# Local attention and feed-forward of two layers: loops on the engines replaced by straight-line programs with constant waits

## The edit

The loop over layers becomes a loop of the program that writes the kernel, so that each layer has code of its own, with buffers named for the layer. The loops of the engines inside become a run over all slots, so every wait has a constant and every slice of the stream a fixed address. The marks (`settle`) of both stages are gone, except those in the helper of the layer norm. The second layer no longer loads the first layer's attention weights at its end.

```diff
-            with nc.Fori(0, DEPTH) as L:
-                local_attention(nc, L, sb, ps, steps, sems_a, env)
-                feed_forward(nc, L, sb, ps, steps, sems_f, env)
+            for L in range(DEPTH):
+                def sbl(name, *shape, **where):
+                    return sb(f"{name}_{L}", *shape, **where)
+
+                def psl(name, *shape):
+                    return ps(f"{name}_{L}", *shape)
+                local_attention(nc, L, sbl, psl, steps, sems_a, env)
+                feed_forward(nc, L, sbl, psl, steps, sems_f, env)
...
-            def one(b, t, n=None):
-                has = lambda k: n is None or 0 <= n - k < NT
+            def one(b, t, n):
+                has = lambda k: 0 <= n - k < NT
                 slot(b, t, lambda k: num(*back(b, t, k, TB)) if k <= TB else num(*back(b - 1, t, k - TB, TB)), has)
-            for t in range(TB):
-                one(0, t, t)
-            with eng.Fori(1, NB) as b:
-                for t in range(TB):
-                    one(b, t)
-            for t in range(LAST):
-                one(NB, t, NT + t)
+            for n in range(NT + LAST):
+                one(n // TB, n % TB, n)
...
                             if has(2):
                                 pe.wait_ge(q["rot"].sem, q["rot"].at(item(2), k + 1))
                                 pe.wait_ge(q["sq"].sem, q["sq"].at(item(2), k + 1))
-                                settle(pe, ready)
...
                         if has(3):
                             pe.wait_ge(q["ex"].sem, q["ex"].at(item(3)))
-                            settle(pe, ready)
...
                         pe.wait_ge(q["ek"].sem, q["ek"].at(item(2)))
-                        settle(pe, ready)
...
         def run(eng, slot):
-            def one(g, u, n=None):
-                has = lambda k: n is None or 0 <= n - k < NB
-                slot(g * 2 + u, u, has)
-            for n in range(2):
-                one(0, n, n)
-            with eng.Fori(1, NB // 2) as g:
-                for u in range(2):
-                    one(g, u)
-            for n in range(2):
-                one(NB // 2, n, NB + n)
+            for n in range(NB + 2):
+                slot(n, n % 2, lambda k: 0 <= n - k < NB)
...
-                env["load_attention"](sp, env["DEPTH"] - 1 - L)
-                sp.wait_ge(env["sems_a"]["w_in"].sem, (L + 2) * (16 * 8))
-                settle(sp, ready)
+                if L + 1 < env["DEPTH"]:
+                    env["load_attention"](sp, L + 1)
+                    sp.wait_ge(env["sems_a"]["w_in"].sem, (L + 2) * (16 * 8))
...
-                        pool.tensor_tensor(XB[u][:, :, :], S[:, bass.ds(b * TB, TB), :],
+                        pool.tensor_tensor(XB[u][:, :, :], S[:, b * TB:(b + 1) * TB, :],
```

More of the change, by code:

```diff
@@ L546, in slot @@
                             pool.wait_ge(q["hps"].sem, q["hps"].at(item(2)))
-                        settle(pool, ready)
                         pool.tensor_copy(xst[t % 2][:, :], S[:, b * TB + t, :]).then_inc(q["xst"].sem, 1)
@@ L712, in slot @@
                                 act.wait_ge(q["pt"].sem, q["pt"].at(item(3), k + 1))
-                            settle(act, ready)
                             for j in range(4 * k, 4 * k + 4):
@@ L869, in slot @@
                             pe.wait_ge(q["hb"].sem, q["hb"].at(n - 1))
-                        pe.matmul(SH[:, :, :], shiftm[:, 0, :], S[:, bass.ds(b * TB, TB), HALF:D],
+                        pe.matmul(SH[:, :, :], shiftm[:, 0, :], S[:, b * TB:(b + 1) * TB, HALF:D],
                                   start=True, stop=False, skip_group_check=True)
-                        pe.matmul(SH[:, 1:TB, :], shiftm[:, 1, :], S[:, bass.ds(b * TB, TB - 1), HALF:D],
+                        pe.matmul(SH[:, 1:TB, :], shiftm[:, 1, :], S[:, b * TB:(b + 1) * TB - 1, HALF:D],
                                   start=False, stop=True, skip_group_check=True).then_inc(q["sh"].sem, 1)
@@ L947, in slot @@
                         dve.wait_ge(q["xb"].sem, q["xb"].at(n - 2))
-                        dve.tensor_tensor(S[:, bass.ds((b - 2) * TB, TB), :], OB[:, :, :], XB[u][:, :, :], ALU.add)\
+                        dve.tensor_tensor(S[:, (b - 2) * TB:(b - 1) * TB, :], OB[:, :, :], XB[u][:, :, :], ALU.add)\
                             .then_inc(q["upd"].sem, 1)
```

## The computation

```
h = shift_token(x)
q, k, v = split(h @ wqkv)
q, k = rotary_xpos(l2norm(q) * q_scale, l2norm(k) * k_scale)
o = local_attention(q, k, v)          # each window sees itself and the one before
x = x + o @ wo
h = layernorm(shift_token(x)) * ln_g + ln_b
a, g = split(h @ w1 + b1)
x = x + (a * gelu(g)) @ w2 + b2
```

## Baseline

| what | value |
|---|---|
| median of 3 runs | 2910.81 us (2910.63 to 2914.46) |
| profiled execution, its own time | 2906.92 us |
| its span in the trace | 2905.2 us, 69005 instructions |
| mean granted TensorE clock | 0.936 |
| TensorE busy | 2555.1 us, 88% |
| VectorE busy | 2188.3 us, 75% |
| ScalarE busy | 1747.0 us, 60% |
| GpSimd busy | 1310.3 us, 45% |
| packets on the two instruction queues (q8, q14) | 37 of 0.61 MB together, 68 of 0.56 MB together |

### One profiled run, no edit

How to read it: one execution, slowest core, us unless ns; L and a number is a source line. 1 busy time by engine, 2 the same in 40 slices (tenths; PEclk the granted TensorE clock), 3 DMA queues, 4 the chain that set the end, 5 groups by cost and what they waited for, 6 DMA issues and landing times. The chain is left out here.

```text
span 2905.2 us, 69005 instructions
## 1 busy us (share of the span) xinstructions
PE 2555.1 (88%) x21568; PEld 1587.8 (55%) x21568; DVE 2188.3 (75%) x5988; ACT 1747.0 (60%) x4075; POOL 1310.3 (45%) x1427
## 2 busy tenths in 40 slices
PE   5699999998998999999989656999999996888786
PEld 2366666665655666666656433455555543444443
DVE  7777778776757787777857665888888873888887
ACT  7777777775436777777744355466666664343433
POOL 6656655563216556665522443233333332333323
PEclk8899999999999999999999877899999997788888
DMA  3111111111001111111100033222222210000000
GB/s 115 31 27 29 29 29 28 27 29 32 0 7 32 29 27 28 29 29 29 28 22 0 0 93 121 60 66 66 66 65 65 65 40 1 8 12 8 11 8 15
DMA packets 66233, 102.42 MB, mean 35 GB/s; under 512 B 16404, under 2 KB 42576, under 8 KB 61392
## 3 DMA queue, kind: packets, MB, share of 16 engines
q1 hardware_dynamic: 65088, 100.73, 13.2%
q10 hardware_dynamic: 1040, 0.52, 0.1%
HBM read 49.58 MB, written 16.78 MB: 23 GB/s over the span
## 5 line engine op out<-in xcount | busy, mean ns | idle before, releaser
L553 POOL TENSOR_TENSOR rot_a<-rot_a,rot_b 128x512 f32<-128x512 f32 x256 | 326.2, 1274 | 452.9 <-DVE rot_b L741 452.9
L1456 DVE TENSOR_REDUCE maxima<-scores_a 128x1 f32<-128x512 f32 (+3 forms) x1024 | 430.1, 482 | 74.6 <-PE scores_a L1356 70.2
L1436 ACT ACTIVATE probs_t<-scores_b 128x1024 f32<-128x1024 f32 x256 | 261.4, 1021 | 229.5 <-PE scores_b L1403 229.4
L557 POOL TENSOR_TENSOR rnorm<-sumsq,mhalf 128x16 f32<-128x16 f32 x128 | 372.6, 2911 | 15.2
L1338 POOL TENSOR_SCALAR_AFFINE_SELECT probs_t<-probs_t 128x384 f32<-128x384 f32 (+1 forms) x512 | 195.8, 406 | 400.8 <-ACT probs_t L1438 400.8
L715 ACT ACTIVATE probs<-scores_ps,score_neg_max 128x128 f32<-128x128 f32 x1024 | 277.9, 383 | 79.0 <-DVE score_neg_max L760 79.0
L576 PE MATMUL qk_ps<-wq,ht 128*128 128x512 f32 x512 | 259.5, 630 | 10.9 <-issue 5.9
L760 DVE TENSOR_REDUCE score_neg_max<-scores_ps 128x8 f32<-128x1024 f32 x128 | 156.7, 1224 | 132.0 <-PE scores_ps L633 131.8
L1354 PE MATMUL scores_a<-k_stack,q_stack 96*128 96x512 bf16 (+3 forms) x1024 | 245.1, 311 | 8.4 <-PEq L1040 6.7
L1654 PE MATMUL experts<-w_routed,u_t 128*128 128x512 f32 x384 | 211.5, 680 | 9.6 <-DVE acc L1806 9.6
L590 PE MATMUL ring<-ident,qk_normed 128*128 128x128 f32 x1024 | 157.1, 276 | 48.1 <-ACT v L677 42.7
(11 more groups left out here) (196 smaller groups left out, 6087.4 us busy)
## 6 DMA issues: line engine op xcount, KB each, us to landing
vx<-v SPq DMA_DIRECT2D x256, 130.0 KB, 2.3
q_stack<-qk_split SPq DMA_DIRECT2D x96, 192.0 KB
k_stack<-qk_split SPq DMA_DIRECT2D x96, 192.0 KB
qk_split<-qk_parts SPq DMA_DIRECT2D x16, 768.0 KB, 3.7
out_dram<-out SPq DMA_DIRECT2D x16, 256.0 KB, 2.3
wq<-in_L_ffn_wqkv SPq DMA_DIRECT2D x3, 768.0 KB, 4.5
q_stack<-neg_max_parts SPq DMA_DIRECT2D x96, 8.0 KB, 2.3
w_routed<-in_L_ffn_Wr SPq DMA_DIRECT2D x1, 1024.0 KB, 5.5
```

Source lines behind the costliest of these rows:

```text
L553: pool.tensor_tensor(A1[:, io], A1[:, io], A2[:, io], ALU.add).then_inc(q["radd"].sem, 1)
L557: pool.tensor_tensor(rn[:, :], ss[:, :], mhalf[:, :], ALU.pow).then_inc(q["rn"].sem, 1)
L1436: act.activation(PT[u][c][:, 0:1024], B[:, 0:1024], ACT.Exp).then_inc(ex.sem, 1)
L1456: last = dve.tensor_reduce(MX[g][:, hh % GH, i:i + 1], A[:, OFF[i]:OFF[i] + (i + 1) * P], AX, ALU.max)
```

## Timing with the edit

New time over old: 0.9938, so faster.

The changed kernel took 2893.93 us (median of 4 runs, 2892.6 to 2895.64), the kernel before beside it 2911.48 us (2910.63 to 2914.46): ratio 0.9938, 95% interval [0.9921, 0.9955], a gain of 17.5 us where 26 were forecast. The two profiled executions differ by less, 2905.2 against 2891.5 us of span: the one before lay near the lower end of that kernel's runs, which reach from 2905.8 to 2916.9 us in this study. In these two traces the difference falls as follows; a stage is counted from its first matmul to the next stage's, the feed-forwards end at the start of their last update of the stream, and the experts begin at the first expert product.

A forecast was written before the change was run, and what follows sets the result against it. The prediction took TensorE to bound the rewritten stretch. It summed 8 us for attention jumps, 5 for the layer loop and 13 for marks and registers to 26 us, giving about 2885 us, between 2858 and 2911 us 8 times in 10.

The forecast's parts named there:

- Jumps of the attention loop: Local attention, inner loop's jump back: some 0.27 us each, 15 jumps in two layers, 8 us to be gained.
- Jump of the layer loop: TensorE's first transpose of the second layer, idle 4.96 us: 4 us gone, and 1 us more where the layer loop ends.
- Marks and registers ahead of TensorE's waits: TensorE's tiles, three marked places each: an estimated 0.1 us a tile, 128 tiles, 13 us to be gained.
- The feed-forward can give back next to nothing: Feed-forward items: TensorE busy 119.77 of 120 us and no work taken away, so next to nothing to gain.
- The rival, fetching of straight code: All engines: never-fetched code stalls TensorE 0.5 us a tile, adding 64 us, about 2949 us; slower by over 0.2%: 0.13.
- What the forecast set against this rival: Causal attention: TensorE's program, said to have no loop, stays busy 147.34 of 150 us at a similar rate of matmuls.

## Review

### Why the time fell by 17.5 us and not by 26

The change made the kernel faster, 2893.93 against 2911.48 us (ratio 0.9938, interval [0.9921, 0.9955]), and the main cause is feed-forward, whose item of one sequence fell from 9.37 to 9.03 us: with layers and feed-forward alone written out, and attention left in its loop, the kernel took 2894.01 us, 15.4 less than the kernel before beside it; with the layer loop alone written out it took 2905.79 us, 3.6 less. The forecast of 2885 us had the direction and, within its range of 2858 to 2911 us, the time, but its largest term was wrong and the largest real one was missing. That it still came within 9 us is in part luck: 13 us counted for marks that cost nothing stand against 9.5 us that feed-forward gave and the forecast put at nothing.

- **Jumps of the attention loop: right in kind.** The forecast took 0.27 us a jump and 8 us in all. In the trace of the kernel before a tile takes 9.247 us at the median and 9.31 us in the mean, 0.25 us more for each fourth tile; 30 jumps would be 7.4 us. After, the mean is 9.247 us too, and the two attention stages as wholes are 2.5 and 3.2 us shorter, 5.7 us.
- **Jump of the layer loop: right, its end too large.** Forecast 4 us and 1 more at the loop's end. From the first layer's last update to the second layer's first transpose 4.92 us passed before and 1.42 after, 3.5 us; from the second layer's last update to the first matmul of causal attention it was 20.8 and 20.6 us, so the end gave 0.2. Causal attention as a whole is 1.0 us shorter; where the other 0.8 come from is not shown. With the layer loop alone written out the kernel took 3.6 us less (2905.79 against 2909.40).
- **Marks and registers ahead of TensorE's waits: wrong, 0 in place of 13 us.** This step read the idle 0.17 us ahead of a weight load as the price of the marks. The same 0.17 us are there after the change, and with all marks put back into the changed kernel the tile stays at 9.25 us (2895.28 us in all). So one mark hides behind the matmuls that still stream. Eight at each of the four places in a tile (the forecast counted three) did not: 10.63 us a tile.
- **"The feed-forward can give back next to nothing": wrong, 9.5 us.** TensorE was busy 119.77 of 120 us there, and the forecast took that for a bound. Yet the item fell from 9.37 to 9.03 us, 4.8 and 4.7 us in the two layers. A ring bounded it, that is, a chain of waits through several engines that each item goes round once: VectorE's update of the stream, GpSimd's power in the layer norm, VectorE's shift and product, TensorE's products, and the next update. Register arithmetic for the waits and the address behind the blocking wait delayed the update by 0.23 us and the power by 0.18 us in each item (0.41 us, of which the item shows 0.35 before TensorE itself becomes the bound), and TensorE's wait for the product was covered by the pipelined record of the matmul ahead. Three runs show the ring. With nothing but GpSimd's wait for the update moved behind the power, and every loop and register left in the kernel before, the item fell to 9.03 us and the kernel to 2902.21 against 2910.88 us. Eight marks ahead of the power in the changed kernel made the item 9.66 us; the same eight with that wait moved left it at 9.03. The Trainium skill, Perfetto Trace Analysis, in its opening note on judging how close a kernel is to roofline, says that "matmul busy time (the `TensorMatrix` row) is a bad metric, because matmuls are pipelined". The trace agrees: 120 us of full busy time held 569 instructions before and 595 after.
- **The rival, fetching of straight code: not seen in attention.** The forecast's way to a slower kernel was that fetching code never run before would stall TensorE 0.5 us a tile, 64 us in all. The two instruction queues moved 2.26 and 0.94 MB after, 0.61 and 0.56 MB before, and the tile's median is 9.247 us in both. What the forecast set against this rival does not hold: it called TensorE's program in causal attention free of loops, but there TensorE goes through a loop of seven rounds, and two of its branches (at 2020.8 and 2094.3 us) lie in the very window that was read, 1950 to 2100 us. The trace of the kernel before has them (line, TensorE's queue, ns min/median/max, first and last start):

```profile
L1273 PEldq COMPARE_BRANCH  x7: 83/215/231, 1947.2 to 2388.3; - x7
```

- **The experts, which no term of the sum had.** They took 451.6 us before and 457.5 after. In twelve profiles with the experts' loop in place, one execution each, the stage took 449.2 to 451.8 us with attention in its loop (four kernels) and 454.7 to 458.6 us with straight attention (eight). The jumps of the experts' own loop carry it: with that loop written out the stage takes 440.4 us with straight attention and 440.6 us with looped. Why these jumps cost more behind straight attention stays open; with 64 more instructions ahead of all this the stage took 454.7 us, which decides nothing.

So of the terms, in the two traces: jumps 5.7, layer jump 3.5, causal attention 1.0, feed-forward 9.5, marks 0, experts -5.9, start -0.3, together 13.5 us of 13.7 (rounding); the medians of the runs differ by 17.5 because the profiled execution before lay near the lower end of that kernel's runs.

The best kernel of this study is the changed one with the loop of the experts written out as well: 2880.97 against 2910.88 us, ratio 0.9905 [0.9890, 0.9921]. With attention left in its loop it is as fast, 2880.07 us on the same chip.

### What to carry to other kernels

Where an engine looks fully busy, count what it passes in the stretch and compare the starts of like instructions: here two products 1.02 us apart, where others were 0.86, and weight loads that sat idle 0.16 us for VectorE's product were the signs on TensorE of a ring that cost 0.35 us an item. Small work on a queue, here register arithmetic and marks, cost nearly in full behind the blocking wait of a ring (0.64 of 0.67 us with eight marks) and nothing beside it: so first move the wait that is not needed away from the head of the ring (two lines won 8.7 us with all loops in place), and write loops out where their jumps or their registers lie on a ring. A loop's jump is to be priced stage by stage: 0.25 us in attention, nothing visible in feed-forward, 3.5 us at the layer loop, and 2 us or more in the experts.

### What was not expected of the hardware

The shift in the layer norm, 4 columns on VectorE with both inputs in SBUF, took 1219 to 1260 ns in all its 64 executions of the two kernels, where it starts 0.06 us behind a GpSimd sum of 128x512 and ends with it; with GpSimd's wait moved, so that the shift came first, its median was 152 ns. The Trainium skill, SBUF — State Buffer, section Who interferes with whom, states that "A DVE instruction with two SBUF inputs contends with a GpSimd instruction that reads SBUF". The trace agrees, and shows how long: the shift took 1.22 us beside the sum, to the sum's end, and 0.15 us ahead of it.

A jump became cheaper when its loop was no longer inside another: in the attention loop a tile took 9.31 us in the mean inside the layer loop and 9.28 us with the layers written out, at the same median of 9.247 us, 0.25 and 0.12 us a jump. Whether the nesting does it, or the registers that the layer loop's counter needed, is not shown; the attention stages as wholes were only 0.2 and 0.4 us shorter.
